# Routed experts on gathered tiles in place of dense experts: 23 tiles of 128 slots, scattered and brought back through DRAM

**Profile.** One profiled execution on the slowest core, in us unless ns is written; L12 is line 12 of the kernel. 1 busy time (PEld: TensorE's weight loads), 2 busy tenths in 40 slices (PEclk: granted clock), 3 DMA queues, 4 the chain that ended last, 5 costly groups with the idle time before them and its releaser, 6 DMA issues. The chain is left out here.

```text
span 598.4 us, 12901 instructions; the slowest of 8 cores (593.1 to 598.4 us)
## 1 busy us (share of the span) xinstructions
PE 537.4 (90%) x5024; PEld 432.0 (72%) x5024; DVE 470.2 (79%) x872; ACT 356.0 (59%) x842; POOL 235.3 (39%) x162
## 2 busy tenths in 40 slices
PE   9769999999767977789999989898989999989895
PEld 7769999999655666566776666677765767666694
DVE  3999999999967788978888867454988888866334
ACT  4757866676331454467767666544557887666423
POOL 3405682432136344455554420233555554511111
PEclk9889999999987898689999999999989999999898
DMA  7495000000020000000000002000100000000001
GB/s 219 105 313 176 2 6 16 1 2 2 0 81 10 2 1 9 19 19 19 21 19 19 2 19 80 1 1 2 28 19 19 19 19 20 19 2 1 2 1 35
DMA packets 13390, 20.20 MB, mean 34 GB/s; under 512 B 3081, under 2 KB 8594, under 8 KB 13330
## 3 DMA queue, kind: packets, MB, share of 16 engines
q1 hardware_dynamic: 13330, 19.38, 11.4%
HBM read 13.81 MB, written 0.52 MB: 24 GB/s over the span
## 5 line engine op out<-in xcount | busy, mean ns | idle before, releaser
L1424 ACT ACTIVATE early<-bank,nmax 128x512 f32<-128x512 f32 (+3 forms) x128 | 66.1, 525 | 80.6 <-PE bank L1053 43.8
L754 POOL TENSOR_TENSOR work<-work,sint 128x512 f32<-128x512 f32 x28 | 37.1, 1346 | 89.9 <-ACT work L739 87.7
L613 PE MATMUL bank<-w,turned 128*128 128x128 f32 x576 | 71.9, 279 | 0.1
L1568 DVE TENSOR_REDUCE nmax<-bank 128x2 f32<-128x1024 f32 (+1 forms) x64 | 51.2, 821 | 24.9 <-PE bank L1230 24.4
L464 ACT ACTIVATE turned<-bank,b 128x256 f32<-128x256 f32 x144 | 56.4, 477 | 23.0 <-PE bank L600 23.0
L613 PEld LDWEIGHTS bank<-w,turned 128*128 128x128 f32 x576 | 68.9, 195 | 1.2 <-ACT turned L464 0.8
L115 POOL TENSOR_TENSOR nrm<-nrm,minus_half 128x16 f32<-128x16 f32 x16 | 58.8, 3674 | 4.9 <-DVE nrm L763 3.7
L559 POOL TENSOR_TENSOR acc<-acc,ys 128x256 f32<-128x256 f32 x32 | 26.6, 831 | 56.6 <-ACT ys L474 56.3
L1524 POOL TENSOR_TENSOR early<-v,rsum 128x512 f32<-128x512 f32 x16 | 27.2, 1700 | 53.6 <-DVE rsum L1575 53.6
L600 PE MATMUL bank<-xH,w1H 128*128 128x256 f32 x144 | 44.0, 305 | 1.3 <-POOL w1L L107 1.3
L1053 PE MATMUL bank<-early 128*64 128x512 f32 (+3 forms) x256 | 41.5, 445 | 0.1
(11 more groups left out here) (270 smaller groups left out, 1520.3 us busy)
## 6 DMA issues: line engine op xcount, KB each, us to landing
v2s<-v SPq DMA_DIRECT2D x30, 130.0 KB, 2.3
w_raw<-in_w SPq DMA_DIRECT2D x3, 768.0 KB, 7.2
w<-in_w SPq DMA_DIRECT2D x3, 768.0 KB, 7.8
early<-early SPq DMA_DIRECT2D x8, 128.0 KB, 2.8
wqkv_raw<-in_wqkv SPq DMA_DIRECT2D x1, 768.0 KB, 5.2
turned<-in_wqkv SPq DMA_DIRECT2D x1, 768.0 KB, 4.3
x<-in_x SPq DMA_DIRECT2D x2, 256.0 KB, 3.5
woT<-in_woT SPq DMA_DIRECT2D x1, 512.0 KB, 7.9
```

The lines of the kernel that those rows point to most:

```text
L613: ins = e.matmul(m["bank"][:, 4 + i % 2, n * P:(n + 1) * P], m["hact"][:, i % 2, f, n * P:(n + 1) * P], m["w2"][:, x, f, :], start=(f == 0 ...
L754: return e.tensor_tensor(o[:, :, :, a:a + half], r[:, :, :, half - a:2 * half - a], m["sint"][:, l, :, t % NT, a:a + half].unsqueeze(2).br ...
L1424: ins = e.activation(m["p1"][:, h, KOFF[k]:KOFF[k] + KLEN[k]], m["bank"][:, FS + h, AT[k]:AT[k] + KLEN[k]], ACT.Exp, bias=m["nmax"][:, p % ...
L1568: ins = e.tensor_reduce(m["nmax"][:, p % 2, k, :], m["bank"][:, FS:FS + 2, AT[k]:AT[k] + KLEN[k]], AX.X, ALU.max, negate=True)
```

**Old kernel.**

| what | value |
| --- | --- |
| median of 3 runs | 601.48 us (599.38 to 634.77) |
| the profiled execution | 600.21 us; span 598.4 us on its slowest core |
| TensorE, matmuls | 537.4 us busy, 90% of the span |
| VectorE | 470.2 us busy, 79% |
| ScalarE | 356.0 us busy, 59% |
| GpSimd | 235.3 us busy, 39% |
| first stage | 0 to 173.6 us |
| GpSimd busy, 40 to 160 us | 52.3 us |
| granted TensorE clock, 60 to 160 us | 1.00 |

**Computes.**

```python
H, F, E, TOP_K, SHARED_SCALE = 128, 512, 8, 2, 0.1
logits = x @ Wg
probs = jax.nn.softmax(logits, axis=-1)
vals, idx = jax.lax.top_k(probs, TOP_K)
weights = vals / (jnp.sum(vals, axis=-1, keepdims=True) + EPS)
cw = jnp.zeros((T, E)).at[jnp.arange(T)[:, None], idx].set(weights)
hpre = jnp.einsum('th,ehf->tef', x, W1) + b1
act = jax.nn.silu(hpre)
y = jnp.einsum('tef,efh->teh', act, W2) + b2
out = jnp.einsum('te,teh->th', cw, y)
shared = jax.nn.silu(x @ Ws1 + bs1) @ Ws2 + bs2
out = out + SHARED_SCALE * shared
```

```python
def t_step(M, kv):
    k_t, v_t = kv
    Mk = jnp.einsum('bhde,bhe->bhd', M, k_t)
    forget = Mk[..., :, None] * k_t[..., None, :]
    write = v_t[..., :, None] * k_t[..., None, :]
    return (M - alpha * forget + beta * write, None)
```

**Modification.** The router's two choices for each token are ranked inside each expert on VectorE and TensorE (a triangular product of the 0/1 choices), which gives every token-choice a slot; each expert's slots are rounded up to tiles of 128, at most 23 tiles on a core (2,048 choices and 8 x 127 of rounding). GpSimd scatters the 2,048 rows of x, each with its number and its weight, into a DRAM tensor, by 16 indirect transfers of 128 rows of 520 bytes. The slots are read back, each tile goes through the one expert that owns it (weights picked by a register), ScalarE scales the result by the weight, and GpSimd scatters each tile to its tokens' rows in a second DRAM tensor, 23 transfers of 128 rows of 512 bytes. These are read back and added by TensorE to the shared expert, which stays dense. Expert and shared products take plain float32 operands instead of three products of parts. Low parts of three weights and the rotary tables move to the chunk attention stage.

```diff
+SLOT_TILES = (TOPK * TT * P + E * (P - 1)) // P
+SLOTS = SLOT_TILES * P
+XW = D + 2
+XID, XCW = D, D + 1
+BROWS = 32 + E
...
+            e.dma_start(m["x_slots"], d["slots"]).then_inc(z["slots_filled"], 16)
...
+            e.wait_ge(m["x_scattered"], 16 * TOPK * TT)
+            for g, (a, b) in enumerate(SLOT_GROUPS):
+                e.dma_start(m["xs"][:, a:b, :], m["x_slots"][a * P:b * P].rearrange("(j p) c -> p j c", p=P)).then_inc(z[f"xs_loaded{g}"], 16)
...
+            e.wait_ge(m["y_scattered"], 16 * SLOT_TILES)
+            for k in range(TOPK):
+                e.dma_start(m["yg"][:, k], m["y_rows"][k * TT * P:(k + 1) * TT * P].rearrange("(t p) d -> p t d", p=P)).then_inc(z["yg_loaded"], 16)
...
+            link(e.tensor_reduce(m["r1st"][:], logits, AX.X, ALU.max))
+            link(e.tensor_tensor(by_tile(shifted), logits, per_tile(m["r1st"][:]), ALU.subtract))
+            link(e.scalar_tensor_tensor(by_tile(wk), by_tile(shifted), 0.0, rank_high, ALU.is_equal, ALU.mult))
+            link(e.tensor_reduce(kk, by_tile(wk), AX.X, ALU.max))
+            link(e.tensor_tensor(by_tile(firsts), by_tile(wk), per_tile(kk), ALU.is_equal))
+            link(e.scalar_tensor_tensor(rest, firsts, MASKED, shifted, ALU.mult, ALU.add))
+            link(e.tensor_reduce(second, by_tile(rest), AX.X, ALU.max))
+            link(e.tensor_tensor(by_tile(wk), by_tile(rest), per_tile(second), ALU.is_equal))
+            link(e.tensor_tensor(by_tile(wk), by_tile(wk), rank_high, ALU.mult))
+            link(e.tensor_reduce(kk, by_tile(wk), AX.X, ALU.max))
+            link(e.tensor_tensor(by_tile(seconds), by_tile(wk), per_tile(kk), ALU.is_equal))
+            e.tensor_tensor(m["chosen"][:], firsts, seconds, ALU.add).then_inc(z["chosen_ready"], 1)
...
+            link(e.scalar_tensor_tensor(by_tile(slot1), before.unsqueeze(1).broadcast_to((P, TT, E)), float(P), by_tile(ranks), ALU.mult, ALU.add
+                                        ))
+            link(e.tensor_tensor(m["pick"][:], m["f12"][:], slot1.unsqueeze(1).broadcast_to((P, TOPK, TT * E)), ALU.mult))
+            link(e.tensor_reduce(m["at"][:], m["pick"][:].rearrange("p k (t e) -> p (k t) e", e=E), AX.X, ALU.add))
+            link(e.tensor_scalar(m["slot_of"][:], m["at"][:], -1.0, None, ALU.add))
...
+            def take_slots(j):
+
+                e.wait_ge(z["xt_done"], j + 1)
+                if j >= 2:
+                    e.wait_ge(z["up_done"], j - 1)
+                e.activation(m["xt"][:, j % 2], m["bank"][:, XY + (j - 2) % 2, 0:P], ACT.Copy).then_inc(z["xt_ready"], 1)
+
+            def activate_slots(j):
+                e.wait_ge(z["up_done"], j + 1)
+                if j >= 2:
+                    e.wait_ge(z["ht_done"], j - 1)
+                e.activation(m["hr"][:, j % 2], m["bank"][:, UP + j % 2, :], ACT.Silu).then_inc(z["hr_ready"], 1)
+
+            def take_hidden(j):
+                e.wait_ge(z["ht_done"], j + 1)
+                if j >= 2:
+                    e.wait_ge(z["y_done"], j - 1)
+                e.activation(m["ht"][:, j % 2], m["bank"][:, HT + j % 2, :], ACT.Copy).then_inc(z["ht_ready"], 1)
+
+            def take_y(j):
+
+                e.wait_ge(z["y_done"], j + 1)
+                e.activation(m["xs"][:, j, 0:D], m["bank"][:, XY + (j + 1) % 2, P:2 * P], ACT.Copy, scale=m["xs"][:, j, XCW:XCW + 1]
+                             ).then_inc(z["y_ready"], 1)
...
+            for j in STEPS:
+                if 0 <= j + 1 < SLOT_TILES:
+                    activate_slots(j + 1)
+                if j + 2 < SLOT_TILES:
+                    take_slots(j + 2)
+                if j >= 1:
+                    take_y(j - 1)
+                if 0 <= j < SLOT_TILES:
+                    take_hidden(j)
+            for s in seqs:
+                e.wait_ge(z["sums_done"], s + 1)
+                e.activation(m["gate"][:, s * T:(s + 1) * T], m["bank"][:, s, :], ACT.Silu).then_inc(z["gate_ready"], 1)
...
-            for i, (g, x) in enumerate(turns):
-                if x == 0:
-                    if g:
-                        e.wait_ge(z["gate_ready"], g)
-                    wait_taken(e, "bias", NB - 1)
-                else:
-                    e.wait_ge(z["y_added"], i)
-                e.wait_ge(z["y_scaled"], i + 1)
-                e.tensor_tensor(m["acc"][:], group(m["gate"], g) if x == 0 else m["acc"][:], m["ys"][:, i % 2, :], ALU.add
-                                ).then_inc(z["y_added"], 1)
...
+            for t in range(TT):
+                for k in range(TOPK):
+                    e.indirect_dma_start(m["x_slots"], bass.IndirectOffsetOnAxis(ap=m["slot_of"][:, k * TT + t:k * TT + t + 1], axis=0),
+                                         m["xe"][:, k, t, :], None).then_inc(m["x_scattered"], 16)
+
+            for j in range(SLOT_TILES):
+                e.wait_ge(z["y_ready"], j + 1)
+                e.indirect_dma_start(m["y_rows"], bass.IndirectOffsetOnAxis(ap=m["xs"][:, j, XID:XID + 1].bitcast(I32), axis=0),
+                                     m["xs"][:, j, 0:D], None).then_inc(m["y_scattered"], 16)
...
-                    for j, (w, t) in enumerate(((m["w1H"], m["xH"]), (m["w1L"], m["xH"]), (m["w1H"], m["xL"]))):
-                        ins = e.matmul(m["bank"][:, 2 * (i % 2) + f // 2, (f % 2) * GC:(f % 2 + 1) * GC],
-                                       w[:, x, f * P:(f + 1) * P], group(t, g), start=(j == 0), stop=(j == 2))
...
+            def turn_slots(j):
+                if j == SLOT_GROUPS[group_of[j]][0]:
+                    e.wait_ge(z[f"xs_loaded{group_of[j]}"], 16)
+                if j >= 2:
+                    e.wait_ge(z["xt_ready"], j - 1)
+                e.transpose(m["bank"][:, XY + (j - 2) % 2, 0:P], m["xs"][:, j, 0:D], m["ident"][:]).then_inc(z["xt_done"], 1)
+
+            def expert_up(j, v):
+                e.wait_ge(z["xt_ready"], j + 1)
+                if j >= 2:
+                    e.wait_ge(z["hr_ready"], j - 1)
+                out = m["bank"][:, UP + j % 2, :]
+                e.matmul(out, m["xt"][:, j % 2], m["w1"][:, bass.ds(v, F0)], start=True, stop=False)
+                e.matmul(out, m["owner"][0:BROWS, j:j + 1].broadcast_to((BROWS, P)), m["b1p"][0:BROWS], start=False, stop=True
+                         ).then_inc(z["up_done"], 1)
+
+            def turn_hidden(j):
+                e.wait_ge(z["hr_ready"], j + 1)
+                if j >= 2:
+                    e.wait_ge(z["ht_ready"], j - 1)
+                for f in range(NF):
+                    ins = e.transpose(m["bank"][:, HT + j % 2, f * P:(f + 1) * P], m["hr"][:, j % 2, f * P:(f + 1) * P], m["ident"][:])
+                ins.then_inc(z["ht_done"], 1)
+
+            def expert_down(j, v):
+                e.wait_ge(z["ht_ready"], j + 1)
+                if j >= 2:
+                    e.wait_ge(z["y_ready"], j - 1)
+                out = m["bank"][:, XY + (j + 1) % 2, P:2 * P]
+                for f in range(NF):
+                    e.matmul(out, m["ht"][:, j % 2, f * P:(f + 1) * P], m["w2"][:, bass.ds(v + f * D, D)], start=(f == 0), stop=False)
+                e.matmul(out, m["owner"][0:E, j:j + 1].bitcast(F32).broadcast_to((E, P)), m["b2"][0:E, :], start=False, stop=True
+                         ).then_inc(z["y_done"], 1)
...
+            experts = {}
+            for j in STEPS:
+                if 0 <= j + 1 < SLOT_TILES:
+                    experts[j + 1] = e.value_load(m["expert_at"][0:1, j + 1:j + 2], min_val=0, max_val=(E - 1) * F0)
+                    expert_up(j + 1, experts[j + 1])
+                if j >= 1:
+                    expert_down(j - 1, experts.pop(j - 1))
+                if j + 2 < SLOT_TILES:
+                    turn_slots(j + 2)
+                if 0 <= j < SLOT_TILES:
+                    turn_hidden(j)
...
+            e.wait_ge(z["kbd_ready"], 1)
+            e.wait_ge(m["late_loaded"], 16 * len(LATE))
+            e.wait_ge(z["y_ready"], SLOT_TILES)
+            chunk_scores(e, m, 0)
...
-            for i in range(2, len(turns)):
-                if i + 1 < len(turns):
-                    hidden(i + 1)
-                if i == len(turns) - 3:
-
-                    e.wait_ge(z["kbd_ready"], 1)
-                    e.wait_ge(m["late_loaded"], 16 * len(LATE))
-                    wait_taken(e, "bias", NB - 1)
-                    chunk_scores(e, m, 0)
-                down(i)
-            e.wait_ge(z["act_ready"], NF * len(turns))
-            e.wait_ge(z["y_scaled"], len(turns))
+                e.wait_ge(z["yg_loaded"], 16 * TOPK)
+                for k in range(TOPK):
+                    ins = e.matmul(m["bank"][:, s, :], m["ident"][:], m["yg"][:, k, s * NT:(s + 1) * NT, :], start=False, stop=(k == TOPK - 1),
+                                   skip_group_check=True)
+                ins.then_inc(z["sums_done"], 1)
+            e.wait_ge(z["ht_ready"], SLOT_TILES)
+            e.wait_ge(z["steps_done"], 1)
+            chunk_steps(e, m).then_inc(z["steps_in_psum"], 1)
```

(149 more changed lines are left out.)

344 lines of the change are left out of this document (154 added, 190 removed).

**Predicted.** The prediction took VectorE's memory scan to bound the first stage, slowed 33 us by GpSimd's elementwise work. From 601.5 us it took off 32 for the scan and added 10 for moved work: 579 us, range 562 to 608.

**Outcome.** Slower: a run takes 2.5% more time than it did.

The changed kernel takes 614.91 us (median of 5, 607.87 to 616.52) against 601.29 us for the kernel before in the same runs. The ratio is 1.0249, 95% interval 1.0227 to 1.0272: slower by 2.5%.

A forecast was written before the change was run, and what follows sets the result against it.

The forecast's parts named there:

- VectorE's scan is set free: First stage: without GpSimd's elementwise work beside it, VectorE's memory scan loses about 4 us instead of 33.
- start earlier: First stage: VectorE's memory scan was expected to begin about 3 us sooner than its 34.5 us.
- the scatters are cheap: First stage, GpSimd: 1.5 us guessed for a scatter, so slots known at 25 us are filled at 50.
- The rival: First stage: GpSimd's 39 scatters at 4 us end near 184, kernel about 635 us; slower by over 2%: chance 0.15.
- the pace of the expert tiles: First stage: about 2.2 us a tile by ScalarE's copies, 50 us for 23, last row out near 110 us.
- The way there: First stage, before the expert tiles: slots known at 25 us are filled by GpSimd's scatters at 50 us.
- what the moved work gives back: Chunk stage: three splits and eight table products cost 9 us beside VectorE, plus 1 us for ScalarE's copies.
- the first stage's end: End of the scan-bound first stage: expected 32 us gained, from an earlier scan start and less loss to GpSimd.

**Why the prediction was wrong.**

The prediction was 579 us, a gain of 22; the kernel took 614.91 us, 13.6 more than before.

**Right: VectorE's scan is set free.** The reason given was that GpSimd's elementwise work slows the scan by 33 us. With that work gone the scan took 92.2 us on cores 4 to 7 and 96.5 to 99.4 on cores 0 to 3, instead of 122.6 to 125.5; the forecast was 92.5 for undisturbed steps and 4 us of loss to the scatters. The loss on cores 0 to 3 is idle time between 43 and 54 us, not slower operations, and the profile doesn't show what the engine waits for. It did not start earlier, though (33.9 to 37.6 us against 34.4 to 35.1; 31.5 was expected). The Trainium skill, "SBUF — State Buffer", section "Who interferes with whom", says that a VectorE instruction with two inputs in SBUF contends with a GpSimd instruction that reads SBUF, and that a reduction never does. The trace agrees on both: means of 465 to 628 ns became 418 or 419 for the three large two-input operations, and the reduction stayed at 407 to 410.

**Right: the scatters are cheap.** 1.5 us each was guessed; the first sixteen came every 1.3 us and were done at 46.5 to 50.0 us, where 50 was expected. The rival, scatters that crawl beside the scan at 4 us each, did not occur.

**Wrong, and the main cause: the pace of the expert tiles.** The step was "about 2.2 us each, by ScalarE's two copies", 50 us for 23 tiles, over near 110 us. TensorE, not ScalarE, sets the pace: 3.75 us a tile without a gap at the full 2.4 GHz. The first tile starts at 50.5 us at the earliest, the last one's rows are out at 144 to 159 us, behind the scan's 126 to 136. ScalarE's copy of 512 columns was sized rightly (0.60 us), but the step never added up TensorE's products: up (with W1) 1.05 us, down (with W2) 1.09, two turns (transposes) 0.77, and two products that only add biases, 0.84. TensorE was already full in the kernel before (99.19 of the 100 us from 60 to 160), with 1.61 us for 128 tokens of an expert. That dense form had no turns and took its biases in ScalarE's activation and in one small product for all experts. From its 1.61 to 3.75 us a tile, the turns make 0.72, the bias products 1.18 (by the run without them, their effect on their neighbours included), and the rest, 0.24, is longer up and down products (1.61 to 1.85). Some two thirds of the routed portions of 128 tokens were saved (64 became 23), and each that was left cost 2.3 times as much. With only the two bias products of a tile left out, a tile took 2.57 us and the kernel 585.35 us, 29.6 less and faster than before; with 12 of 23 tiles computed it took 587.7. In both cases every scatter and both trips through DRAM were still there.

**Missed: what the way back through DRAM puts behind the tiles.** The way there was forecast: the slots were to be filled at 50 us, and the first tile started at 50.5 to 55.6 us on cores 4 to 7, though at 61.3 to 65.2 on the others. (The dense experts had begun at 17.8.) The way back had no term in the forecast. On core 6, one of the four whose VectorE had no idle time, 9.5 us pass from the last rows to the first sum, the sums take 5.4 us more, and the memory's chunk steps stand behind them in TensorE's order, though their own data were ready at 132.9 us. With the way back left out (rows of the input in place of the scattered ones) the kernel took 603.85 us, 11 less. The Trainium skill, "DMA: Bandwidth & Descriptors", section "Anatomy of one DMA — SWDGE (gpsimd) path", gives a DMA some 2 us of fixed time, most of it the receipt of the write. The trace is in line for the scatter, 2.3 us from the start of the last one to the issue of the load behind it; that load took 4.8 us to land, the moving of its 512 KB in it.

**Missed: the stage's bound moved from VectorE to TensorE, whose granted clock varies.** Before, all eight cores ended the first stage within 2.6 us, by the scan. Now it ends by TensorE's chain, which starts late on some cores (63.9 us against 46.8 for the end of the shared expert) and in a second trace of the same kernel runs at 0.50 of the clock for some 40 us on two cores (6.41 us a tile). There the ends lie between 170.8 and 186.7 us. The forecast had no term for it. The median core of the five executions is 5 to 7 us slower than the median core before (600.2 to 602.5 against 595.3), but the slowest is what counts: 612.6 to 614.7 in four of them, against 598.4.

**Oversized: what the moved work gives back.** 10 us were put down for three splits and eight table products in the chunk attention stage; the stretch from that stage's start to the next attention's first maxima grew by 3.4 us in the median core (76.4 to 79.8); in two more traces of the changed kernel it was 80.8 and 82.3. In it GpSimd is full while VectorE is not; busy us from 200 to 210 us, core 1 (PE, PEld, DVE, ACT, POOL, clock):

```profile
200.00:210.00 10.00, 8.40 (x70) 5.60 (x69) 5.34 (x9) 3.48 (x5) 10.00 (x10) 0.54 0.05 16
```

The forecast took VectorE for 96% busy there, from one later slice of 10 us (9.58 us, core 5; 8.76 in the slice of the same times now, core 1); it is not full all along. That this growth comes from the moved work alone is argued, not tested.

Together: the first stage's end moved by -5 to +11 us over the cores of the traced execution, where -32 was expected, and the next stage costs 3.4 more; that makes the median core 5 to 7 us slower. The slowest core comes 11 to 12 us behind the median one, where it was 3. The time is 13.6 us longer.

**What to carry to other kernels.**

When a change makes one engine's work smaller and its form new, add up the new form on every engine, product by product, before naming the one that sets the pace: gathered tiles bring turns, bias rows and register-picked weights that the dense form did not have, and a third of the tiles at 2.3 times the cost is not a third of the time. Count the path that the work takes, not its sum: here slots, scatter, tiles and return stood in series for 133 us (26.0 to 159.0 us on core 6), although the tiles alone are 86. If a stage is bound by an engine of steady pace, moving its bound to TensorE also brings the spread of TensorE's clock into the time of the slowest core.

**What the hardware showed that was not expected.**

- Two products that only add bias rows cost more than their own time: 0.84 us by their own steps, 1.18 us (3.75 to 2.57) when they are taken out of a tile.
- Sixteen indirect transfers of 128 rows of 520 bytes went out every 1.3 us, on four cores beside a VectorE that had no gap; on core 6 each took 0.96 to 1.21 us.
- TensorE, busy without a gap, was granted 0.50 of its clock for some 40 us on two cores of a trace (6.41 us a tile), and 1.00 on core 4 with the same program. With the way back left out, and with small products ahead of the tiles, it was granted 0.81 for over 80 us on two cores of a die (4.31 us a tile) and 1.00 on the other two. The cause is open.
- At the end of the first scatters the four cores of one die lost 11 to 17 us to the end of the shared expert: on core 1 TensorE waited 1.2 to 2.2 us before each of six products (43 to 54 us), for nothing that the profile shows. The share of the DMA engines doesn't tell the dies apart: from 40 to 55 us it was 0.56, 0.18 and 0.50 in steps of 5 us on core 1, and 0.51, 0.22 and 0.86 on core 6, which did not wait. In one trace they were cores 0 to 3, in another of the same program cores 4 to 7. The cause is open.
